# Normalised rows written straight into the PSUM banks of the low-rank product

**Trace summary.** How to read it: one execution, slowest core, us unless ns; L and a number is a source line. 1 busy time by engine, 2 the same in 40 slices (tenths; PEclk the granted TensorE clock), 3 DMA queues, 4 the chain that set the end, 5 groups by cost and what they waited for, 6 DMA issues and landing times.

```text
span 1834.9 us, 31988 instructions; the slowest of 8 cores (1826.8 to 1834.9 us)
## 1 busy us (share of the span) xinstructions
PE 1709.7 (93%) x10422; PEld 1082.2 (59%) x10447; DVE 1306.3 (71%) x1783; ACT 810.0 (44%) x1330; POOL 770.3 (42%) x644
## 2 busy tenths in 40 slices
PE   6999999999999999999999897998989999898887
PEld 4544345454764848567584764847558475584753
DVE  7568787876776777766667667677776777768666
ACT  5774004032350615326073562735627355373551
POOL 5701454220141826400126456364453744636446
PEclk9999999999999999999999999999989999999899
DMA  9756541644342252453217547275472755727424
GB/s 288 224 195 207 175 150 47 166 143 123 105 103 97 68 155 79 112 167 99 104 53 158 115 113 160 64 160 113 128 144 69 152 115 133 133 70 163 93 63 87
DMA packets 126699, 233.61 MB, mean 127 GB/s; under 512 B 69717, under 2 KB 69926, under 8 KB 126538
## 3 DMA queue, kind: packets, MB, share of 16 engines
q1 hardware_dynamic: 102922, 163.79, 31.6%
q0 software_dynamic: 23616, 67.79, 17.6%
HBM read 150.27 MB, written 66.58 MB: 118 GB/s over the span
## 4 chain that ended last, share of the span: by engine, by line
PE 59%; DVE 13%; DVEq 8%; POOL 7%; issue 6%; DMA 3%; ACT 2%; ACTq 1%; SPq 0%; POOLq 0%
PE K L1003 29%; PE K L929 15%; PE K L906 9%; PE K L922 4%; DVEq L1459 3%; DVE wreg L1297 2%; DMA wreg<-w2t 2%; POOL pring L661 2%; DVE sum L1404 2%; POOL pring L669 2%; ACT g L1973 1%; DVE preb L1637 1%; POOL acc L661 1%; DVEq L1245 1%; POOL acc L669 1%
## 5 line engine op out<-in xcount | busy, mean ns | idle before, releaser
L1973 ACT ACTIVATE g<-K,b1c_s,alpha 128x256 bf16<-128x256 f32 x768 | 371.5, 566 | 394.8 <-DVE K L1367 276.2
L929 PE MATMUL K<-s2T,g 128*128 128x512 fp8e4 x1792 | 419.7, 391 | 28.9 <-DVE u2f L1460 28.9
L929 PEld LDWEIGHTS K<-s2T,g 128*128 128x128 bf16 x1792 | 179.1, 101 | 246.1 <-issue 57.7
L1003 PE MATMUL K<-xn_a,s1T 128*128 128x256 bf16 x2304 | 281.2, 278 | 4.6 <-ACT u3s L1983 4.6
L1003 PEld LDWEIGHTS K<-xn_a,s1T 128*128 128x128 fp8e4 x2304 | 255.4, 115 | 18.1 <-issue 7.2
L1003 PE MATMUL K<-tb,sa 128*128 128x256 bf16 x1536 | 194.7, 281 | 49.4 <-DVE p1f L1361 49.4
L929 PE MATMUL K<-t,g 128*128 128x512 fp8e4 x896 | 202.5, 379 | 4.1 <-DVE g L1423 3.3
L1003 PEld LDWEIGHTS K<-tb,sa 128*128 128x128 fp8e4 x1536 | 153.3, 100 | 74.7 <-issue 54.3
L626 POOL TENSOR_TENSOR stt<-ve,konst 128x1 f32<-128x1 f32 x64 | 62.4, 974 | 287.7 <-DVE ve L1250 287.7
L906 PE MATMUL K<-xn_a,s1T 128*128 128x512 bf16 x748 | 169.1, 379 | 4.5 <-ACT s1T L1870 2.7
L1881 ACT ACTIVATE g<-K,b1c_s,alpha 128x512 bf16<-128x512 f32 x128 | 98.3, 775 | 159.6 <-PE K L906 152.0
(11 more groups left out here) (260 smaller groups left out, 2681.3 us busy)
## 6 DMA issues: line engine op xcount, KB each, us to landing
pring<-x SPq DMA_DIRECT2D x91, 512.0 KB, 3.7
xbr<-x SPq DMA_DIRECT2D x56, 512.0 KB, 6.0
out<-pring POOLq DMA_DIRECT2D x43, 512.0 KB, 5.4
wreg<-w2t SPq DMA_DIRECT2D x32, 512.0 KB, 4.7
wreg<-opwz SPq DMA_DIRECT2D x32, 512.0 KB
acc<-x SPq DMA_DIRECT2D x21, 512.0 KB, 4.0
out<-acc POOLq DMA_DIRECT2D x20, 512.0 KB, 5.6
wreg<-w1t SPq DMA_DIRECT2D x16, 512.0 KB, 7.7
```

The source lines that it names most:

```text
L929: mm = t_.matmul(bank[:, :], left(k), right(k), start=(first and k == 0), stop=(k == 15), skip_group_check=True)
L1003: mm = t_.matmul(bank[:, 256 * a: 256 * a + 256], left, right, start=(kind in (1, 2, 5) and a == 0 and c == 0), stop=(c == 3), skip_group_ ...
L1973: ins = s.activation(g0[:, 512 * m + cols_from: 512 * m + cols_from + 256], k[:, 256 * a: 256 * a + 256], AF.Gelu, bias=b1c[:, m: m + 1], ...
```

**Timings so far.**

| | before |
|---|---|
| time, median of 3 | 1849.39 us (1840.5 to 1850.0) |
| profiled execution: its own time | 1836.77 us |
| its span (slowest core) | 1834.9 us (cores 1826.8 to 1834.9) |
| PE / DVE / ACT / POOL busy | 1709.7 (93%) / 1306.3 (71%) / 810.0 (44%) / 770.3 (42%) us |
| granted clock of TensorE, mean of the span | 0.971 to 0.975 on the eight cores |
| of 107 us from 1085 us on (about one Z tile): PE / DVE busy, clock | 100.07 / 78.55 us, 0.95 |
| of 107 us from 550 us on (a tile ahead of tile 8) | 103.62 / 76.74 us, 0.97 |
| `add_b2` on GpSimd (L661), mean | 2600 ns |
| `add_branch` on GpSimd (L669), median | 2353 ns |
| `xn` / `sq` on ScalarE (L1930 / L1940), median | 1243 / 1057 ns |
| `pre` half / `branch` on VectorE (L1628 / L1637), median | 679 / 1277 ns |

**Task.**

```python
xn = _layernorm(x, axis=-1)
# attention branch, per sequence of 4096 rows
h_mean = mean(xn, axis=1)                      # -> omega, G, vq code
lie_out = (xn[:, :, :64] @ G) @ omega_out_w.T + omega_out_b
out = xn + omega_mix * lie_out + vq_mix * vq_contribution
branch = out * rsqrt(mean(out * out) + 1e-6) * norm_w
# feed-forward, with binarised weights (alpha * sign(w))
ffn = gelu(xn @ bw1.T + b1) @ bw2.T + b2        # 1024 -> 4096 -> 1024
x = x + branch + ffn
```

**Patch.** The two PSUM banks 5 and 6 become one tensor `PB` of 128 x 1024. ScalarE writes the normalised rows there, and TensorE adds the lie on top (`start=False`), so `pre` is gone; `sq` and `branch` read `PB`. There is one `PB` where there were two SBUF buffers, so `xn` of a block waits for `branch` of the block before, and `lie` waits for `xn`. `prime` writes the banks once ahead of tile 8. The places of `lie`, `xn`, `sq` and `branch` in the lists of the engines are new, `branch` of the eighth block moves from the next tile's first stage to the end of its own, `token_sums` stands one product earlier, and the GpSimd list follows. Ahead of tile 8 the statistics (`stats`), their sums (`accum`), sums of weights and the passes over the projection weights (`ttr`) are spread differently over tiles 2 to 7.

```diff
-STAT_FIRST = {4: {5: 38, 6: 39, 7: 40}, 5: {1: 44, 2: 45, 3: 46, 4: 47, 5: 48, 6: 49, 7: 50},
+STAT_FIRST = {4: {5: 38, 6: 39, 7: 40}, 5: {1: 45, 2: 46, 3: 47, 4: 48, 5: 49, 6: 50, 7: 51},
               6: {1: 57, 2: 58, 3: 59, 4: 60, 5: 61, 6: 62, 7: 63}}
-STAT_SECOND = {2: {0: 29, 2: 30, 6: 31}, 3: {2: 36, 9: 37}, 4: {1: 41, 6: 42, 9: 43},
-               5: {0: 51, 2: 52, 5: 53, 6: 54, 7: 55, 9: 56}}
+STAT_SECOND = {2: {0: (29, 30), 2: (31,)}, 3: {0: (36,), 6: (37,)}, 4: {0: (41,), 2: (42,), 6: (43,), 10: (44,)},
+               5: {0: (52, 53), 2: (54,), 6: (55,), 10: (56,)}}
+ADD_SECOND = {2: {0: 29, 1: 30, 3: 31}, 3: {3: 36, 9: 37}, 4: {1: 41, 3: 42, 8: 43}, 5: {0: 52, 1: 53, 3: 54, 7: 55}}
+ADD_FIRST = {5: {1: 44}, 6: {1: 56}}
+SUM2_AT = {5: (0, 1), 7: (2, 3), 8: (4, 5), 10: (6, 7)}
+SUM3_AT = {0: (0, 1), 2: (2, 3)}
 TTR_FIRST = {4: {1: (13, 14), 2: (14, 15), 3: (15, 16), 4: (16, 17)},
-             7: {1: (9, 10), 2: (10, 11), 3: (11, 13), 4: (13, 14), 5: (14, 16), 7: (16, 17)}}
-TTR_SECOND = {3: {0: (10, 11), 1: (11, 12), 6: (12, 13)},
-              6: {3: (0, 1), 5: (1, 3), 6: (3, 4), 7: (4, 6), 8: (6, 7), 9: (7, 8), 10: (8, 9)}}
+             7: {1: (5, 7), 2: (7, 9), 3: (9, 11), 4: (11, 13), 5: (13, 15), 7: (15, 17)}}
+TTR_SECOND = {3: {1: (10, 11), 5: (11, 12), 10: (12, 13)},
+              6: {3: (0, 1), 5: (1, 2), 6: (2, 3), 9: (3, 4), 10: (4, 5)}}
...
-LIE_FIRST = {1: 0, 4: 1, 6: 2}
-LIE_SECOND = {1: 3, 4: 4, 7: 5, 9: 6, 12: 7}
-LIE_FIRST_END = {1: 0, 3: 1, 4: 2, 6: 3}
-LIE_SECOND_END = {1: 4, 3: 5, 6: 6, 8: 7}
+LIE_FIRST = {1: 0, 3: 1, 5: 2}
+LIE_SECOND = {1: 3, 3: 4, 6: 5, 9: 6, 13: 7}
+LIE_SECOND_END = {1: 3, 3: 4, 5: 5, 7: 6, 9: 7}
+XN_FIRST = {2: 1, 4: 2, 7: 3}
+SQ_FIRST = {1: 0, 3: 1, 5: 2}
+BRANCH_FIRST = {2: 0, 4: 1, 6: 2}
+BRANCH_SECOND = {0: 3, 2: 4, 5: 5, 9: 6}
+BRANCH_SECOND_END = {0: 3, 2: 4, 3: 5, 6: 6, 8: 7}
 
 
 def lie_h(t):
-    if t < Z0:
-        return {}
-    return LIE_FIRST_END if t == NTILE - 1 else LIE_FIRST
+    return LIE_FIRST if t >= Z0 else {}
...
-    KB = [ctx.enter_context(nc.psum_tensor(f"K{i}", [128, 512], F32)) for i in range(8)]
+    KB = [ctx.enter_context(nc.psum_tensor(f"K{i}", [128, 512], F32)) for i in range(5)]
+    PB = ctx.enter_context(nc.psum_tensor("PB", [128, 1024], F32))
+    KB += [PB[:, 0: 512], PB[:, 512: 1024], ctx.enter_context(nc.psum_tensor("K7", [128, 512], F32))]
...
+        def block_done(b):
+            add_b2(*b)
+            add_branch(*b)
+            store_z(*b)
+
         for t in range(Z0, NTILE):
             blocks = blocks_of(t)
-            if t > Z0:
-                add_branch(*blocks_of(t - 1)[7])
-                store_z(*blocks_of(t - 1)[7])
+            for n in range(4):
+                block_done(blocks[n])
+            store_y(t, 0)
+            block_done(blocks[4])
+            add_b2(*blocks[5])
+            store_y(t, 1)
+            store_y(t, 2)
+            add_branch(*blocks[5])
+            store_z(*blocks[5])
+            store_y(t, 3)
+            add_b2(*blocks[6])
             if t < NTILE - 1:
-                for n in range(2):
-                    add_b2(*blocks[n])
-                    add_branch(*blocks[n])
-                    store_z(*blocks[n])
-                add_b2(*blocks[2])
-                add_branch(*blocks[2])
-                store_z(*blocks[2])
-                store_y(t, 0)
-                add_b2(*blocks[3])
-                add_branch(*blocks[3])
-                store_z(*blocks[3])
-                add_b2(*blocks[4])
-                store_y(t, 1)
-                store_y(t, 2)
-                add_branch(*blocks[4])
-                store_z(*blocks[4])
-                add_b2(*blocks[5])
-                store_y(t, 3)
-                add_branch(*blocks[5])
-                store_z(*blocks[5])
                 store_y(t, 4)
-                add_b2(*blocks[6])
                 add_branch(*blocks[6])
...
-            if n >= 1:
-                t_.wait_ge(dve_pre, n)
+            t_.wait_ge(act_xn, n + 1)
             if t >= Z0:
                 t_.wait_ge(act_xh, t - F0 + 1)
             else:
                 t_.wait_ge(ld_xh[k % 2], 16 * (k // 2 + 1))
             t_.wait_ge(pool_one, 1)
-            t_.wait_ge(dve_mb, 2)
             w = xh_of(t, j)
             M = Mb[t // 8]
-            t_.matmul(KB[5][:, :], w, M[0:65, 0:512], start=True, stop=True)
-            t_.matmul(KB[6][:, :], w, M[0:65, 512:1024], start=True, stop=True).then_inc(pe_lie, 1)
+            t_.matmul(KB[5][:, :], w, M[0:65, 0:512], start=False, stop=True, skip_group_check=True)
+            t_.matmul(KB[6][:, :], w, M[0:65, 512:1024], start=False, stop=True,
+                      skip_group_check=True).then_inc(pe_lie, 1)
+
+        def prime():
+            t_.wait_ge(dve_mb, 2)
+            for hf in range(2):
+                for q in range(4):
+                    mm = t_.matmul(KB[5 + hf][:, 128 * q: 128 * q + 128], eyeb[:, :], eyeb[:, :],
+                                   start=(q == 0), stop=True, skip_group_check=True)
+            mm.then_inc(pe_prime, 1)
...
+            if t >= Z0:
+                n = (BRANCH_SECOND_END if t == NTILE - 1 else BRANCH_SECOND).get(x)
+                if n is not None:
+                    branch(*blocks_of(t)[n])
...
-            if z:
-                pre(ZN[z[4 if last else 3]])
-                branch(*z[3 if last else 2])
             in_second(t, 0)
             v.wait_ge(pe_w, w + 3)
...
-            if z and last:
-                branch(*z[4])
-            elif z:
-                branch(*z[3])
-                pre(ZN[z[4]])
             in_second(t, 2)
             v.wait_ge(pe_w, w + 5)
             row_sums(1, 0, 16)
...
-            if z and last:
-                pre(ZN[z[6]])
-            elif z:
-                branch(*z[4])
-                pre(ZN[z[5]])
             in_second(t, 5)
             v.wait_ge(pe_w, w + 8)
...
             v.tensor_tensor(u2s[:, :], p1s[:, :], KB[2][:, :], ALU.add).then_inc(dve_w, 1)
-            if z and last:
-                pre(ZN[z[7]])
-            elif z:
-                branch(*z[5])
-                pre(ZN[z[6]])
             in_second(t, 7)
+            if seven_next:
+                token_sums(t + 1)
             v.wait_ge(pe_w, w + 10)
             y_scaled(t, 4, KB[1])
             last_sum(t, 1)
             in_second(t, 8)
-            if z and last:
-                branch(*z[7])
-            if seven_next:
-                token_sums(t + 1)
             v.wait_ge(pe_w, w + 11)
             v.tensor_tensor(p1s[:, :], p1s[:, :], KB[2][:, :], ALU.add).then_inc(dve_w, 1)
-            if z and not last:
...
-            if z and not last:
-                pre(ZN[z[7]])
+            if t >= Z0 and not last:
+                branch(*blocks_of(t)[7])
...
                 copy_p1(t, p)
                 add_c22(t, p - 1)
                 add_c11(t, p)
+                if t >= Z0 and p in BRANCH_FIRST:
+                    branch(*blocks_of(t)[BRANCH_FIRST[p]])
                 copy_u2(t, p)
                 in_first(t, p)
                 if p == 6:
                     first_sums(t, 0)
-                if z and p == 1 and t > Z0:
-                    branch(*blocks_of(t - 1)[7])
-                if z and last:
-                    if p in (2, 4, 5):
-                        pre(ZN[z[p // 2 - (1 if p < 5 else 0)]])
-                    if p in (3, 6, 7):
-                        branch(*z[{3: 0, 6: 1, 7: 2}[p]])
-                elif z:
-                    if p in (2, 5):
-                        pre(ZN[z[p // 3]])
-                    if p in (4, 7):
-                        branch(*z[p // 3 - 1])
             add_c22(t, NP - 1)
-            if z:
-                pre(ZN[z[3 if last else 2]])
-
-        def pre(n):
-            pb = preb[n % 2]
-            v.wait_ge(act_xn, n + 1)
-            v.wait_ge(pe_lie, n + 1)
-            v.tensor_tensor(pb[:, 0: 512], pb[:, 0: 512], KB[5][:, :], ALU.add)
-            v.tensor_tensor(pb[:, 512: D], pb[:, 512: D], KB[6][:, :], ALU.add).then_inc(dve_pre, 1)
...
             v.wait_ge(pool_r2, n + 1)
             if n == 0:
                 v.wait_ge(ld_gb, 32)
-            v.scalar_tensor_tensor(pb[:, :], pb[:, :], rstd2[:, n % 4: n % 4 + 1], gamma_rep[:],
+            if n >= 2:
+                v.wait_ge(pool_z, n - 1)
+            v.scalar_tensor_tensor(pb[:, :], PB[:, :], rstd2[:, n % 4: n % 4 + 1], gamma_rep[:],
                                    ALU.mult, ALU.mult).then_inc(dve_z, 1)
...
-            if n >= 2:
-                s.wait_ge(pool_z, n - 1)
-            else:
-                s.wait_ge(dve_mb, 2)
-            s.activation(preb[n % 2][:, :], xslot(t, j), AF.Identity,
+            if n >= 1:
+                s.wait_ge(dve_z, n)
+            else:
+                s.wait_ge(pe_prime, 1)
+            s.activation(PB[:, :], xslot(t, j), AF.Identity,
                          bias=stt[:, nmc(gg): nmc(gg) + 1],
```

(111 more changed lines are left out.)

**Effect.** Change in run time: -4.2%.

| | before | after |
|---|---|---|
| time, median | 1849.7 us (4 runs, 1840.5 to 2032.06) | 1786.16 us (4 runs, 1767.82 to 1965.9) |
| ratio after / before | | 0.9583 (95% interval 0.9514 to 0.9652) |
| profiled execution: its own time / its span | 1836.77 / 1834.9 us | 1767.82 / 1766.0 us |
| granted clock of TensorE, eight cores | 0.971 to 0.975 | 0.990 to 0.993 |
| start of the first lie, mean of eight cores | 918.9 us | 904.4 us |

The kernel became faster by 4.2% (3.5 to 4.9%), which is 77 us of 1849. The medians also count executions in which cores of one die ran at a lower clock (one of before, 2032.06 us, and two of after, 1800.88 and 1965.9 us); the ratio leaves these out and compares 1840.5, 1849.39 and 1850.0 us with 1767.82 and 1771.44 us.

What follows compares the result with a forecast made beforehand. TensorE was taken to bound the kernel, held up by VectorE twice per tile in tiles 8 to 15. The terms 51 + 10 - 11 + 3 = 53 us gave 1796 us, with 1768 to 1830 us in 8 of 10 cases.

Steps and rivals of the forecast that it cites:

- Behind the eighth product VectorE loses three pre and the wait for the scale of the seventh block; it should then reach p1f before TensorE does: Tiles 8 to 15, before the next tile's first half: TensorE's p1f wait and its slowing vanish, 38 + 13 = 51 us gained.
- The first wait stays in part: Tiles 8 to 15, u2f wait before the eighth product: only one pre goes there, so 10 of its 48 us gained.
- The slow clock, 36 us at stake: Tiles 8 to 15, TensorE work slowed after waits: 8 x 2.8 us for u2f plus 7 x 1.9 us for p1f.
- The new wait of lie, 11 us: Single buffer, tiles 8 to 15: the fifth block's lie comes 1.4 us too early for xn, 8 x 1.4 us lost.
- The tiles ahead of tile 8, 3 us: Ahead of tile 8: new places of statistics gain 3 us, with about 17 us idle there.
- The rival, two lies per tile holding TensorE for 3 us each: Eight tiles: one-buffer ring holds two lies, slow clock costs 2.8 us; adds 93 us, ending at 1889 us; slower: chance 0.07.

**Why the prediction held, and which of its terms did not.**

The forecast was 1796 us, 53 us faster, with the time of pre (VectorE's two adds of a PSUM bank per block) as the main lever. The kernel took 1786 us in the median. By its ratio of 0.9583 to before it is 77 us faster, and the spans of the two profiled executions differ by 68.9 us. So the direction was right, and the median lies in the range of 1768 to 1830 us, but the gain was larger than forecast, and the two lowest executions (1767.8 and 1771.4 us) lie at the range's lower end. The total of tiles 8 to 15 was near: 50 us forecast (51 for p1f, 10 for u2f, 11 lost at lie), 54.0 us measured. That is luck in part, since the terms within it missed in both directions.

**The main cause.** In tiles 8 to 15 TensorE was held up twice a tile by VectorE, and each hold-up had a cause of its own. The wait for u2f ahead of the eighth product came from the work of pre: with pre cut from 512 to 32 columns and nothing else changed, it fell from 26.3 to 4.8 us and those tiles took 23.6 us less. The wait for p1f (VectorE's copy of a PSUM bank that TensorE must not write before), ahead of the next tile's first half, came from the order: with pre kept and the order changed, so that a single branch and none waiting for GpSimd stood between the ninth and the twelfth product, it fell from 37.8 to 3.1 us and those tiles took 28.5 us less. Both together took 53.0 us off, against 54.0 us by the change. The order of that run is not the change's own, which was not measured with pre in its old form; that it earns the same is an inference from the property they share and from the sum.

**"Behind the eighth product VectorE loses three pre and the wait for the scale of the seventh block; it should then reach p1f before TensorE does", 51 us.** The wait did vanish (37.8 to 2.8 us), but the step gave the work and the order one price, and it misread the trace of before. There the seventh block's branch waited for nothing in tiles 8 to 14; it was the sixth's that waited for GpSimd, 2.1 to 3.6 us. And only two of the three pre stood ahead of the copy of p1f. Losing pre alone did nothing for p1f: with pre cut TensorE still waited 41.8 us for it. The sixth branch came 8.6 to 8.7 us behind the fifth and the copy of p1f 15.6 to 15.8 us behind the sixth, as before. VectorE still waited 3.4 to 3.6 us for GpSimd there, and two of its instructions beside GpSimd's adds became 1.0 us longer each (the multiply for p1f 2.04 instead of 1.04 us, a subtraction 2.59 instead of 1.60 us). It was the new places of the branches that counted, and they were worth 28.5 us, not 51.

**"The first wait stays in part", 10 of 48 us.** This term was mis-sized the other way. With pre cut alone the wait for u2f fell by 21.5 us, and in the kernel after it is gone. The chain through GpSimd was rightly seen to be unchanged, and the branch ahead of u2f still waited 1.82 us for it; but the wait of TensorE was about 3 us per tile. In tile 9 of the kernel after, 1.2 us of pre are gone, the branch comes 1 us earlier against the end of the seventh product (8.0 us ahead of it where it was 7.0), and the sum behind it takes 1.21 us where it had taken 2.53: 3.5 us together, which covers the wait.

**The slow clock, 36 us at stake.** Too much. Busy time of TensorE fell by 19.8 us from the first lie on, with nearly all low-clock stretches gone (mean granted clock 0.96 before, 0.99 after). The prediction had taken the 2.8 us of one tile for all eight, but of the eight waits for u2f three had no slowed product behind them, and the other five cost 10.4 us together instead of 22.4.

**The new wait of lie, 11 us.** It is there as reasoned for the fifth block: 1.07 us in six tiles and 1.42 us in one, 7.8 us where 11 us had been counted. Not seen were 12.1 us in the last tile, where the blocks follow each other with less feed-forward work between them, and 14.1 us at the copy of u2f, since a branch (1.28 us) now stands ahead of it in three passes of each first stage. Not counted on the other side were the 6.9 us that lie had waited for pre before.

**The tiles ahead of tile 8, 3 us.** Mis-sized: 14.5 us, of which the new places of statistics, sums and weight passes alone gave 9.7 us. The p1f waits there, 11.9 us, went to 0.4 us. The prediction went by the idle time in slices of 107 us and not by the waits in them, which were of the same kind as those in the later tiles. What gave the other 4.8 us is open: moving only the token sums one product earlier gave 0.3 us, and two kernels with the same instructions ahead of tile 8 differ by 3.1 us (904.4 and 907.5 us), so most of it is within what such a mean can tell.

**The rival, two lies per tile holding TensorE for 3 us each.** It did not come about in the kernel after. But its mechanism is real: with about 95 us of adds put on VectorE in the kernel after, directly ahead of each branch, lie waited 26.8 us, the copy of u2f 50.2 us, and tiles 8 to 15 took 953 us, 40 us more than before. With that much work on VectorE the new order and the one buffer do not pay.

**What to carry to other kernels.**

Work taken off an engine shortens only those stretches of its list that the work itself fills. Ask first what each wait of the busiest engine hangs on, then price work and order separately. Here the distance from the sixth branch to the copy of p1f, 15.6 to 15.8 us, was the same with pre full and with pre cut, since a step of GpSimd set the pace in between. Moving branches behind the work that TensorE needed was worth 28.5 us, while 64 blocks of adds of 2 x 0.68 us (87 us) cut to a sixteenth of their width were worth 23.6 us. Short waits may cost only themselves, but look at the matmuls behind each: in the kernel after none behind up to 1.7 us was slowed, and with adds put back nine of 22 halves behind 2 us were.

**What the runs showed of the hardware.**

**Which waits were followed by a low clock.** The timeline of TensorE in the kernel before shows products of the same shape behind waits for u2f of nearly the same length:

```profile
1220.38 3.61 PE L929 MATMUL K<-s2T,g 128*128 128x512 fp8e4 x16 [2.88 <-DVE u2f L1460]
```

```profile
1446.63 5.30 PE L929 MATMUL K<-s2T,g 128*128 128x512 fp8e4 x16 [3.21 <-DVE u2f L1460]
```

The granted clock over the product that took 3.61 us was 1.00, the level of 2.4 GHz. Over the one of 5.30 us its mean was 0.68, so that product ran in part at the level of 1.2 GHz; in tile 9 it was 0.80 in the wait of 3.05 us and 0.56 over the product of 6.38 us behind it. Of the eight products behind such waits five took 4.91 to 6.57 us and three, behind 2.87, 2.88 and 3.18 us, 3.61 us, so the length of the wait alone does not tell. All seven halves behind p1f waits of 3.88 to 6.08 us took 1.65 to 1.87 us instead of 1.04 us. In the kernel after, no half or product behind a wait of up to 1.7 us was slowed. With adds put back into it, nine of 22 halves behind waits of 1.97 to 1.99 us took 1.17 to 1.77 us; with the order changed and pre cut, a half behind 2.18 us took 1.77 us and one behind 2.16 us 1.04 us. The Trainium skill, "TensorE: Matmul & The Clock Gate", section "What's actually happening", has it that the clock is throttled by default and activity releases it. The traces agree so far as the granted clock fell in or behind a wait and was back at 1.00 some microseconds of work later (1.00 over the 3.65 us behind the product of 6.38 us).

**VectorE and GpSimd get in each other's way in SBUF.** These are VectorE and GpSimd at the same time, in the kernel after:

```profile
1084.59 1.85 DVE L1459 TENSOR_TENSOR u2f<-u2f,alpha 128x512 f32<-128x512 f32 x1
...
1087.32 0.69 DVE L1459 TENSOR_TENSOR u3s<-u3s,alpha 128x512 f32<-128x512 f32 x1
```

```profile
1083.24 2.64 POOL L669 TENSOR_TENSOR pring<-pring,b_rep 128x1024 f32<-128x1024 f32 x1
```

The same multiply with both inputs in SBUF takes 1.85 us beside the add of GpSimd and 0.69 us when that is over; a sum of the next tile's tokens takes 3.52 us beside an add of GpSimd (1095.50 to 1098.49) and 0.68 us alone. The multiply ends at 1086.44, 0.56 us behind the end of GpSimd's add (1085.88), as if it had run almost wholly then. The Trainium skill, "SBUF — State Buffer", section "Who interferes with whom", says that an instruction of VectorE with two inputs in SBUF contends with one of GpSimd that reads SBUF, since its second input comes through a read interface that they share, and that the shared ports are an exclusive lock; these rows agree. Of the 128 adds of pre in the kernel before, each with one operand in PSUM, none took more than 689 ns. It is this that gave part of the freed time back: in the kernel after the multiply for p1f took 1.89 to 2.24 us in tiles 8 to 14 instead of 1.04 us, since it now starts near the beginning of GpSimd's add of a block (0.65 us behind it in tile 9) and no longer near its end (1.87 us behind it).
